# Three edits to a two-layer spectral kernel: norm statistics by columns, stores begun on two engines, energies summed on GpSimd

### Which function is being tuned?

```python
def _gn(v, G=32, eps=1e-5):
    B_, H_, W_, C_ = v.shape
    g = v.reshape(B_, H_, W_, G, C_ // G)
    m = jnp.mean(g, axis=(1, 2, 4), keepdims=True)
    s = jnp.var(g, axis=(1, 2, 4), keepdims=True)
    return ((g - m) / jnp.sqrt(s + eps)).reshape(v.shape)
...
x = x + _L0_conv_ref(_gn(x), L0_conv_weight_real, L0_conv_weight_imag)
x = x + _L1_conv_ref(_gn(x), ...)        # its parts, inside:
    a = _inorm(p + xa, attn_w, attn_b)   # p: mixed images after the attention
    an = _inorm(a, norm2_w, norm2_b)
    m = _fno_layer(an, m0cw, m0sw, H, W, inner_norm=True, act=True)   # its inner norm needs the variance
    m = _fno_layer(m, m1cw, m1sw, H, W, inner_norm=True, act=False)   # of the filtered spectrum: an energy
    out = _inorm(m, mon_w, mon_b) + a
```

### What does the change do?

Three edits, each in a stage of its own.

1. Second norm: the sums go through 16 one-column matmuls (image by image, channels on partitions), a matmul with the group matrix, short VectorE operations on 128 x 8 and 128 x 16 tiles, and, for scale and shift each, a placed 128 x 256 tile and a matmul with ones that spreads it over the partitions.
2. Mixed images: SyncE begins two of the four stores of each step; ScalarE begins the other two, between the wait for both halves of the tile and the square.
3. Spectrum: the matmul of each step that added the squares is gone. GpSimd adds the squares in a 128 x 256 tile, and one matmul after the last step brings the sum into the bank.

```diff
@@ second norm, TensorE
-                    for k in range(2):
-                        nc.tensor.matmul(ps[4 + k][:, :], K("ones"), acc[:, k * 512:(k + 1) * 512], start=True, stop=True)
-                        last = nc.tensor.matmul(ps[6 + k][:, :], K("ones"), acq[:, k * 512:(k + 1) * 512], start=True, stop=True)
+                    for k, t in enumerate((acc, acq)):
+                        for b in range(B):
+                            last = nc.tensor.matmul(ps[4][:, B * k + b:B * k + b + 1], t[:, b * N:(b + 1) * N], K("ones")[:, 0:1],
+                                                    start=True, stop=True)
                     last.then_inc(tot_ps, 1)
+                    pe.wait_ge(tot_sb, 1)
+                    nc.tensor.matmul(ps[5][:, 0:2 * B], K("grp"), col_sums[:, :], start=True, stop=True).then_inc(mean_ps, 1)
+                    pe.wait_ge(scale_placed, 1)
+                    nc.tensor.matmul(ps[6][:, 0:B * 32], K("ones"), placed[:, 0:B * 32], start=True, stop=True).then_inc(scale_ps, 1)
+                    pe.wait_ge(shift_placed, 1)
+                    nc.tensor.matmul(ps[7][:, 0:B * 32], K("ones"), placed[:, B * 32:], start=True, stop=True).then_inc(shift_ps, 1)
@@ second norm, ScalarE
-                    nc.scalar.activation(gn2_scale[:, :], grp[:, 256:512], ACT.Sqrt).then_inc(root_ready, 1)
+                    nc.scalar.activation(root[:, :], grp[:, B:], ACT.Sqrt).then_inc(root_ready, 1)
+                    act.wait_ge(scale_ps, 1)
+                    nc.scalar.copy(gn2_scale[:, :], ps[6][:, 0:B * 32])
@@ second norm, VectorE
-                    for k in range(2):
-                        for q, c0 in ((4, 0), (6, 256)):
-                            link(nc.vector.tensor_reduce(grp[:, c0 + 128 * k:c0 + 128 * k + 128],
-                                                         ps[q + k][:, :].rearrange("p (g j) -> p g j", j=GRP), AX.X, ALU.add))
-                    link(nc.vector.tensor_scalar_mul(grp[:, :], grp[:, :], 1.0 / PERGRP))
-                    mean, var = grp[:, 0:256], grp[:, 256:512]
+                    nc.vector.tensor_copy(col_sums[:, :], ps[4][:, 0:2 * B]).then_inc(tot_sb, 1)
+                    dve.wait_ge(mean_ps, 1)
+                    link(nc.vector.tensor_copy(grp[:, :], ps[5][:, 0:2 * B]))
+                    mean, var = grp[:, 0:B], grp[:, B:]
...
-                    inv_std(dve, link, var, gn2_scale[:, :], tmp[:, :], var_ready, root_ready, 1)
-                    link(nc.vector.tensor_tensor(gn2_shift[:, :], mean, gn2_scale[:, :], ALU.mult))
-                    link(nc.vector.tensor_scalar_mul(gn2_shift[:, :], gn2_shift[:, :], -1.0))
+                    inv_std(dve, link, var, root[:, :], tmp[:, :], var_ready, root_ready, 1)
+
+                    def place(k, values, ready):
+                        nc.vector.tensor_tensor(placed[:, k * B * 32:(k + 1) * B * 32].rearrange("w (b g) -> w b g", b=B),
+                                                K("pick").unsqueeze(1).broadcast_to([P, B, 32]),
+                                                values[:, :].unsqueeze(2).broadcast_to([P, B, 32]), ALU.mult).then_inc(ready, 1)
+                    place(0, root, scale_placed)
+                    link(nc.vector.tensor_tensor(shift[:, :], mean, root[:, :], ALU.mult))
+                    link(nc.vector.tensor_scalar_mul(shift[:, :], shift[:, :], -1.0))
+                    place(1, shift, shift_placed)
+                    dve.wait_ge(shift_ps, 1)
+                    nc.vector.tensor_copy(gn2_shift[:, :], ps[7][:, 0:B * 32])
@@ spectrum, GpSimd
+                    nc.gpsimd.memset(sq_sum[:, :], 0.0).then_inc(cleared, 1)
+                    pool.wait_ge(cleared, 1)
+                    with pool.Fori(0, FT) as i:
+                        for u in range(2):
+                            pool.wait_ge(*now(sq_sb, i, u))
+                            pool.wait_ge(*prev(added, i, u))
+                            pool.sem_inc(add_begun, 1)
+                            nc.gpsimd.tensor_tensor(sq_sum[:, :], sq_sum[:, :], sq[u][:, :], ALU.add).then_inc(added[u], 1)
@@ spectrum, TensorE
-                    def energy(i, u, first=False):
-                        pe.wait_ge(*now(sq_sb, i, u))
-                        nc.tensor.matmul(E, K("twos"), sq[u][:, :], start=first, stop=False).then_inc(e_ps[u], 1)
...
-                        if not first:
-                            energy(n - 1 + u, 1 - u, first=(type(n) is int and n + u == 1))
...
+                    for u in range(2):
+                        pe.wait_ge(added[u], done(added, FT))
+                    nc.tensor.matmul(E, K("twos"), sq_sum[:, :], start=True, stop=False)
@@ spectrum, ScalarE (twice)
-                        act.wait_ge(*prev2(e_ps, i, u))
+                        act.wait_ge(*prev2(added, i, u))
@@ mixed images
+            def store_y(eng, g, lines, u, b):
+                eng.dma_start(y_d[:, lines, (4 * g + b) * N:(4 * g + b + 1) * N],
+                              y[u][32 * b:32 * b + 32, :].rearrange("t (y w) -> t y w", w=N)).then_inc(stored[u], 16)
...
-                                for b in range(4):
-                                    sp.dma_start(y_d[:, bass.ds(16 * i + 8 * u, 8), (4 * g + b) * N:(4 * g + b + 1) * N],
-                                                 y[u][32 * b:32 * b + 32, :].rearrange("t (y w) -> t y w", w=N)).then_inc(stored[u], 16)
+                                for b in range(2):
+                                    store_y(sp, g, bass.ds(16 * i + 8 * u, 8), u, b)
...
                         for h in range(2):
                             act.wait_ge(*now(y_sb[h], i, u))
+                        for b in range(2, 4):
+                            store_y(act, g, lines, u, b)
                         act.wait_ge(*prev(reduced, i, u))
                         nc.scalar.activation(sq, y[u], ACT.Square).then_inc(squared, 1)
```

More of the change, by code:

```diff
@@ L103, in shape_constants @@
         ("g1", g1), ("g2", np.concatenate([ar, ai], 1)), ("above0", (np.arange(P) % 64 > 0) * 1.0),
+        ("pick", (np.arange(P)[:, None] == GRP * np.arange(N // GRP)[None, :]) * 1.0),
         ("fold", fold), ("k0", k0), ("grp", grp),
@@ L779, in build @@
             acc, acq = sb("s3_sum", CW), sb("s3_sumsq", CW)
-            grp, tmp = sb("s3_grp", 512), sb("s3_tmp", 256)
+            col_sums, grp = sb("s3_cols", 2 * B), sb("s3_grp", 2 * B)
+            root, shift, tmp = (sb("s3_" + n, B) for n in ("root", "shift", "tmp"))
+            placed = sb("s3_placed", 2 * B * 32)
             x_in, d_in, stored = sem("s3_x_in", 4), sem("s3_d_in", 4), sem("s3_stored", 2, 16)
@@ L783, in build @@
             squared, summed, sqsummed = (sem("s3_" + n, None, 1) for n in ("squared", "summed", "sqsummed"))
-            zeroed, tot_ps, lk, var_ready, root_ready = (sem("s3_" + n) for n in ("zeroed", "tot_ps", "link", "var_ready", "root_ready"))
+            zeroed, tot_ps, tot_sb, lk, var_ready, root_ready = (
+                sem("s3_" + n) for n in ("zeroed", "tot_ps", "tot_sb", "link", "var_ready", "root_ready"))
+            mean_ps, scale_placed, shift_placed, scale_ps, shift_ps = (
+                sem("s3_" + n) for n in ("mean_ps", "scale_placed", "shift_placed", "scale_ps", "shift_ps"))
             with nc.Block() as block:
@@ L1498, in build @@
             h0 = sb("s8_h0", NIMG)
-            g_in, t_ps, t_sb, y_ps, y_sb, j_ps, pr_sb, c_sb, sq_sb, e_ps = (
+            sq_sum = sb("s8_sq_sum", NIMG)
+            added, cleared, add_begun = sem("s8_added", 2, 1), sem("s8_cleared"), sem("s8_add_begun")
+            g_in, t_ps, t_sb, y_ps, y_sb, j_ps, pr_sb, c_sb, sq_sb = (
                 sem("s8_" + n, 2, s) for n, s in (("g_in", 0), ("t_ps", 1), ("t_sb", 1), ("y_ps", 1), ("y_sb", 1), ("j_ps", 1),
-                                                  ("pr_sb", 0), ("c_sb", 1), ("sq_sb", 0), ("e_ps", 1)))
+                                                  ("pr_sb", 0), ("c_sb", 1), ("sq_sb", 0)))
             h_ps, h_sb, d_ps, d_sb, e0_ps, shift_ps, sum_sb = (
@@ L1597, in _ @@
                     act.wait_ge(d_ps, 1)
-                    act.wait_ge(*prev2(e_ps, FT, 0))
+                    act.wait_ge(*prev2(added, FT, 0))
                     nc.scalar.activation(sq[0][:, :], ps[7][:, 0:NIMG], ACT.Square).then_inc(d_sb, 1)
@@ L1754, in out_pixels @@
                     def out_pixels(g, i, k, n, more):
+                        lines = bass.ds(8 * k, 8)
                         u = n % 2
```

### What does the profiler show before the change?

One profiled execution on the slowest core, in us unless ns is written; L12 is line 12 of the kernel. 1 busy time (PEld: TensorE's weight loads), 2 busy tenths in 40 slices (PEclk: granted clock), 3 DMA queues, 4 the chain that ended last, 5 costly groups with the idle time before them and its releaser, 6 DMA issues. The chain is left out here.

```text
span 2103.5 us, 103811 instructions
## 1 busy us (share of the span) xinstructions
PE 1663.5 (79%) x43034; PEld 1404.0 (67%) x43034; DVE 1319.1 (63%) x2716; ACT 1072.3 (51%) x2322; POOL 580.6 (28%) x631
## 2 busy tenths in 40 slices
PE   5797365566884997745999999889996999996775
PEld 1697355556883896643666666678784999985675
DVE  3365765564884777984444444454554688875888
ACT  6343466662442666962444444334443555553655
POOL 0265100000004991002444444002010555541110
PEclk9899688888997997986999999999998999997998
DMA  9597799997984882000000000122846543423997
GB/s 392 163 275 215 281 417 417 417 388 265 371 333 131 248 251 105 0 0 2 0 0 0 0 0 0 34 73 88 249 131 169 181 138 121 140 101 150 400 369 298
DMA packets 176551, 384.56 MB, mean 183 GB/s; under 512 B 13920, under 2 KB 100192, under 8 KB 176096
## 3 DMA queue, kind: packets, MB, share of 16 engines
q1 hardware_dynamic: 110944, 274.40, 37.2%
q10 hardware_dynamic: 60928, 92.42, 12.6%
q0 software_dynamic: 4608, 16.78, 2.0%
HBM read 261.52 MB, written 122.03 MB: 182 GB/s over the span
## 5 line engine op out<-in xcount | busy, mean ns | idle before, releaser
L1450 DVE COPY s_hx<-bank 128x512 f32<-128x512 f32 x264 | 170.1, 686 | 203.3 <-PE bank L1398 203.3
L665 PE MATMUL bank<-s_mov,s_w 128*32 128x32 f32 x8320 | 142.1, 240 | 132.5 <-DMA s_w<-in_w 117.6
L1450 ACT COPY s_hx<-bank 128x512 f32<-128x512 f32 x264 | 141.8, 589 | 197.7 <-PE bank L1398 197.7
L665 PEld LDWEIGHTS bank<-s_mov,s_w 128*32 128x32 f32 x8320 | 130.3, 133 | 144.2 <-DMA s_w<-in_w 134.4
L1398 PE MATMUL bank<-s_diag,s_col 32*32 32x256 f32 x8448 | 201.0, 391 | 17.9 <-POOL s_diag L1371 8.1
L1654 PE MATMUL bank<-cst,s_chunk 128*64 128x128 f32 x1536 | 201.2, 288 | 14.5 <-POOL s_chunk L1717 6.4
L1654 PEld LDWEIGHTS bank<-cst,s_chunk 128*64 128x64 f32 x1536 | 187.1, 189 | 24.2 <-issue 7.4
L1655 PE MATMUL bank<-cst,s_chunk 128*64 128x128 f32 x1536 | 201.3, 289 | 0.0
L1655 PEld LDWEIGHTS bank<-cst,s_chunk 128*64 128x64 f32 x1536 | 187.1, 189 | 0.0
L1664 PE MATMUL bank<-cst,s_half 128*128 128x128 f32 x1024 | 133.1, 285 | 42.9 <-ACT s_half L1672 42.9
L1398 PEld LDWEIGHTS bank<-s_diag,s_col 32*32 32x32 f32 x8448 | 112.0, 104 | 75.2 <-issue 50.1
(11 more groups left out here) (376 smaller groups left out, 3876.8 us busy)
## 6 DMA issues: line engine op xcount, KB each, us to landing
s_w<-in_w SPq DMA_DIRECT2D x80, 832.0 KB, 13.4
s_x<-in_x SPq DMA_DIRECT2D x96, 512.0 KB, 5.7
s_y<-y_d SPq DMA_DIRECT2D x48, 512.0 KB, 4.0
s_raw<-xs_d SPq DMA_DIRECT2D x16, 1040.0 KB, 15.6
ds_d<-s_d POOLq DMA_DIRECT2D x32, 512.0 KB, 7.9
s_d<-ds_d SPq DMA_DIRECT2D x32, 512.0 KB, 6.3
x_d<-s_x ACTq DMA_DIRECT2D x32, 512.0 KB, 6.6
s_x<-x_d SPq DMA_DIRECT2D x32, 512.0 KB, 3.7
```

The lines of the kernel that those rows point to most:

```text
L665: last = nc.tensor.matmul(ps[g][32 * q:32 * q + 32, 32 * jj:32 * jj + 32], wv[:, j, q, :], mcol[:, q, j, :], start=True, stop=True, tile_p ...
L1450: op(hx5[:, b0:b0 + 2, :, r, :], ps[bank][:, :].rearrange("p (b n c) -> p b n c", b=2, n=8)).then_inc(bank_sb[bank], 1)
```

### How fast was the old version?

| what | value |
|---|---|
| time, median of 3 | 2105.03 us |
| the profiled execution | 2105.33 us, span 2103.5 us |
| PE, DVE, ACT, POOL busy | 79%, 63%, 51%, 28% of the span |
| second norm's statistics, last sum on DVE to last shift | about 634 to 651 us |
| spectrum stage | about 1345 to 1413 us |
| mixed images, step loops | 1455 to 1514 us and 1550 to 1611 us |

### What was expected?

Each edit acts in its own barrier-closed stage: matmuls and serial VectorE work, the spectrum's pace passing from TensorE to VectorE, the mixed-image loop through ScalarE. 2105 - 5 - 7 + 13 = 2106 us, 8 in 10 between 2096 and 2114.

### Faster or slower?

Run time went up by 0.54%.

The kernel after takes 2115.3 us (median of 11 runs, 2107.2 to 2120.37) beside 2103.43 us for the kernel before (11 runs, 2094.88 to 2110.52): a ratio of 1.0054, 95% interval 1.0039 to 1.0069, so it is slower by 0.54%, about 11 us. The forecast was 2106 us, 2096 to 2114, no change that counts, so the measured time lies above its range.

A forecast was written before the change was run, and what follows sets the result against it.

The forecast's parts named there:

- 5 us off for the second norm: Second norm: 16 short matmuls about 4.3 us and the rest about 6, against 6.24 us waiting plus 9.4 of VectorE.
- 7 off for the spectrum: Spectrum stage: some 32 steps paced by TensorE at 1.8 us fall to about 1.55 us, 7 us off.
- 13 more for the stores: Mixed images: ScalarE's two stores lengthen the loop, 0.45 us x 30 steps, 14 us more, less 1 us at the end.
- a loop of 4.2 us against 3.71: Mixed images: the 3.15 us loop plus two stores closes in about 4.2 us, above the present 3.71 us pace.
- The reckoned 1 us off at the end: Mixed images: the last stores start earlier, which takes 1 us off.
- The alternative that was named: Mixed images: a store costs ScalarE only 0.35 us and overlaps the wait; 3 us lost, 2096 us; faster side 0.22.
- The estimate from four loads begun in a row: Mixed images: four loads begun in a row by ScalarE take 2.36 us, so about 0.5 to 0.6 us each.
- The other alternative: Spectrum stage: VectorE and GpSimd hinder each other and the stage's gain is lost, 2112 us; slower side 0.25.
- the pace passes to VectorE at 1.55 us: Spectrum stage: without the energy matmuls VectorE, not TensorE, sets the step at about 1.55 us; GpSimd's addition fits in that.

### Why was the prediction wrong?

**The outcome and its main cause.** The kernel became 0.54% slower, about 11 us. The cause is the store edit: alone it made the kernel 0.94% slower (interval 0.64 to 1.24%, 2119.39 beside 2099.66 us), and with the stores put back on SyncE what is left of the change is 0.49% faster than before (0.19 to 0.78%). In the mixed-image stage VectorE's move, ScalarE's square and VectorE's reduction follow one another in each step. ScalarE begins its two stores between the move and the square, and that takes about 1.04 us of its queue: the squares stand 4.29 us apart where the same loop, loads included, closed in 3.24 when it waited for no transfer. With the same two stores on the same ScalarE, but begun behind the square, they stood 3.49 us apart and the kernel was 0.76% faster than before (0.47 to 1.04%). So the place is shown, and not only argued.

**The step that failed.** The forecast was a sum: 5 us off for the second norm, 7 off for the spectrum, 13 more for the stores. The runs give about 20 us more for the stores and about 10 less for the other two together (interval 4 to 16). So the term for the stores, 13 us where 20 came, carries most of the miss. The 12 us reckoned for the other two edits came near the 10 measured by luck: in their own stages they gave 2.4 and 1.9 us.

**Mixed images: the mechanism was right, the term too small.** The prediction had the stores inside the loop, a loop of 4.2 us against 3.71, and 13 us more. The trace has 4.29 us in most steps and 20.1 us more (201.4 to 221.5 us for the stage). The groups' intervals give 16.7 us of it where 14 were reckoned: 4.24 and 4.31 us a step in the mean, about 0.56 us more than before, where 0.45 was used although 4.2 less 3.71 is 0.49. The rest was put at nothing: 2.6 us lie between the groups (39.4 to 42.0 us from the last square of one to the first of the next) and 2.0 us ahead of the first square, of which about 1 us is the first pair of stores. The reckoned 1 us off at the end is there too (1.3 us).

The stretch between the groups goes with TensorE's clock. In the changed kernel TensorE was busy for 0.77 of the 5.6 us behind the last square, and in the next 5 us it was granted 0.59, between its two levels of 1.2 and 2.4 GHz; ScalarE's copies, which wait for TensorE, stood 3.2 us apart there and 1.96 us apart once 1.00 was granted. Before, TensorE was busy for 2.18 of the 4.6 us behind the last square, 1.00 was granted throughout, and the copies stood 1.96 us apart nearly from the start. Over the whole stretch it took 39.4 us at 1.00 before, 39.0 at 1.00 with the stores behind the square, 40.7 at 0.96 with all stores on SyncE, 42.0 at 0.92 in the changed kernel and 42.2 at 0.88 with the store edit alone. The order agrees, but no run changed the clock by itself.

**The alternative that was named did not come.** It was that a store costs ScalarE 0.35 us and overlaps the wait, for 2096 us. The record of one store is indeed 0.35 us long, but two stores held up the square by 1.04 us, or by 0.88 us in the steps where ScalarE begins no load. The estimate from four loads begun in a row, 2.36 us, was the better guide than the duration of one record. The other alternative, 2112 us if VectorE and GpSimd hinder each other in the spectrum stage (by its own terms 2113), had the right mechanism for a part of that stage, but a size that no run shows: the hindrance was worth 1.7 us.

**What splitting the stores could have given.** Before, ScalarE and VectorE waited 15.9 and 6.5 us in the first group for stores to land. In the changed kernel both waits are gone, and the longer loop has eaten more than they were worth. With the stores behind the square the split gained: 2084.78 us against 2091.71 with all four on SyncE, and 194.6 against 201.0 us for the stage. The Trainium skill, page "DMA: Bandwidth & Descriptors", section "Issuing engines are not separate DMA queues", says that transfers begun by different engines run on the same 16 DMA engines and interleave, so that a second engine saves only the time to begin them. The runs agree as far as they go: what decided was whose queue time was spent where. With two stores on each engine behind the square TensorE paced the step, a bank every 1.75 us without a wait and two banks a step, while the DMA engines were busy for 0.95 of the time (0.91 before). How near the transfers then are to setting the pace themselves, no run shows.

**Spectrum: the wrong step was "the pace passes to VectorE at 1.55 us".** 7 us off were reckoned, 1.9 came: 1.85 to 1.78 us a step. The prediction looked at busy sums (TensorE 58.47 of 60 us, VectorE 41.45) and took the next fullest engine for the next bound. Two bounds that no busy sum shows stood right behind TensorE. One is a ring of waits: ScalarE squares VectorE's newest tile ahead of copying the transposes, TensorE mixes from that copy, VectorE sums what was mixed. The other is GpSimd's addition itself (725 ns, reckoned to fit in a step), beside which VectorE's 128x256 scaling went from 353 to 481 ns in the mean and up to 898. Each was tried, in one execution each:

| spectrum stage | 31 intervals between squares, us | mean of the 33 scalings, ns |
|---|---|---|
| before | 57.2 | 353 |
| changed | 55.3 | 474 |
| changed, addition of 8 columns instead of 256 | 53.6 | 354 |
| changed, transposes ahead of mixing | 52.3 | 366 |
| the same and squares one step later | 51.6 | 543 |

The hindrance alone is worth 1.7 us, shown by the short addition. The ring is shown only in part, because each new order also changed where scaling and addition meet. With the transposes ahead, the scaling was back near its own time, and the gain of 3.0 us holds both. With the squares later as well, TensorE's wait for copies fell from 6.0 to 0.2 us, yet the gain was only 0.7 us more, while the scaling went back up to 543 ns: 6.3 us of VectorE's time. Taking all of that off would give about 45 us, an estimate at its most hopeful, since the short addition gave VectorE 3.9 us back and the stage only 1.7. In that last order TensorE was busy for 49.6 of the 51.6 us and VectorE for 42.1; what sets its step is open, and no run took both bounds away at once.

On the hindrance, the Trainium skill, page "SBUF — State Buffer", section "SBUF: two separate sides", says that GpSimd shares a pair of ports with VectorE's operations in a two-port mode or with two SBUF inputs, and that whichever starts first holds it for its whole instruction. The traces agree for this scaling in both directions: where an addition over all 256 columns had begun first and the two overlapped, the scaling ended 0.14 to 0.17 us behind the addition's end; where the scaling had begun about 0.1 us ahead, the addition took 0.81 to 0.84 us instead of 0.72. A piece of the changed kernel's timeline shows both:

```profile
1374.56 0.72 POOL L1550 TENSOR_TENSOR s_sq_sum<-s_sq_sum,s_sq 128x256 f32<-128x256 f32 x1 [0.61 <-ACT s_sq L1615]
1374.95 0.49 DVE L1641 TENSOR_SCALAR s_pr<-s_ys,small 128x256 f32<-128x256 f32 x1
...
1376.55 0.35 DVE L1641 TENSOR_SCALAR s_pr<-s_ys,small 128x256 f32<-128x256 f32 x1
1376.66 0.82 POOL L1550 TENSOR_TENSOR s_sq_sum<-s_sq_sum,s_sq 128x256 f32<-128x256 f32 x1 [1.38 <-ACT s_sq L1615]
```

The 0.14 to 0.17 us are less than the scaling's own 0.35, so not all of it stood behind the addition. VectorE's operations that read a bank (425 and 478 ns after, 425 and 483 before) did not grow. Which of the two kinds the page names the scaling is, no run shows.

**Second norm: right in kind, half the size.** 5 us off were reckoned, 2.4 came. VectorE's tail went from 9.4 to 6.1 us, as thought. The 16 one-column matmuls were priced at 4.3 us and took 7.1: in the trace each is two passes with a full 128-column weight load, 32 in all at 0.22 us, longer than the four 512-column ones they replaced (6.2 us). TensorE was granted half its clock there (0.50, its 1.2 GHz level) after 6.8 us of idling; the four wide ones, after as long an idle time, had 0.61. What the 16 would take at the full clock no run shows.

**The sum.** By stages the traces give -2.4 - 1.9 + 20.1 = +15.8 us; the two medians give about 11. By the runs it is +0.94% and -0.49%, about 20 and -10 us. So the two small edits may bring more than the 4.3 us that their own stages show; the interval, 4 to 16 us, leaves that open. In every trace with them the norm's consumer, the stage right behind it, ran 1.7 to 2.8 us faster (127.1 to 128.2 us between its first and last square, against 129.9 and 130.1 without); why is open, and the rest is within what single traces differ by in stages that no edit touches (from the last square of the stage before it, the last stage took from 206 to 217 us).

### What carries over to other kernels?

Beginning a transfer cost ScalarE's queue about half a microsecond here (0.88 to 1.04 us for two stores), though its record is 0.35 us long. Before moving issues to another engine, find the loop of waits that this engine stands in, and put them behind the instruction that others wait for, not ahead of it: here the same two stores cost 20 us in one place and gained about 7 us, against all four on SyncE, one line further down. And when the fullest engine is relieved, follow the ring of waits through all engines at once instead of taking the next busy sum for the new pace. A reordering that opens one wait can also make two other engines meet: read the durations of the instructions again, and not only the waits.

### What was not expected of the hardware?

- A VectorE scaling of 128x256 from and to SBUF took 0.35 us alone and up to 0.90 us beside a GpSimd addition of 0.72 us; with the addition cut to 8 columns (0.20 us) the longest was 0.37 us. A scaling that started 0.10 us ahead kept its 0.35 us, and then the addition took 0.82 us.
- A matmul with one moving column and 128x128 weights in f32 cost two records of 0.22 us, 7.1 us for 16 of them, at a granted clock of 0.50.
